# Loading order, value-row waits and gate rows at the start of a fused attention and local-attention kernel

## Chip, cores and metric

One core of one Trainium2 chip runs the whole program. The metric is the time of one execution in device microseconds (us); for the kernel before, the median of three executions without the profiler is 1298.11 us. Times inside the trace are counted from the start of the profiled execution's span.

## The reference, cut to what matters

`x` holds 8 batches of 512 tokens by 128 features. `c` gives per-batch shifts, scales and gates. Two blocks follow each other; the first (called A here) is a channel attention whose key and value rows are a plain reshape of the projected tokens, and the second (called B) is a two-layer local-attention network.

```python
mod = (silu(c) @ wmod).reshape(8, 6, 1, -1); sa, ca, ga, sb, cb, gb = mod[:, 0..5]
ga = sign(ga) * maximum(abs(ga), 0.25)          # gb likewise
h = layernorm(x) * (1 + ca) + sa
q, k, v = ((h @ W + bias).reshape(8, 16, 8, 512) for each of q, k, v)   # a row-major view: 16 heads, 8 channels, 512
attn = softmax(einsum('bhdt,bhds->bhts', k, v) * temperature)           # 512 x 512 per head
x = x + ga * einsum('bhdt,bhts->bhds', q, attn).reshape(8, 512, 128)
h = layernorm(x) * (1 + cb) + sb
x = x + gb * local_network(h)     # 2 layers: rotary, windowed attention of 8 heads, gated MLP
```

## The kernel before, in words

**Streams.** Work is cut into three streams of steps, and a table of letters for each engine (`ORDER`, merged by `merge`) sets in which order that engine issues them: `a` is block A for all 8 batches, `x` is block B for batches 0, 1, 2, 4, 6, and `y` is block B for batches 3, 5, 7. Stream `y` uses memory that A gives back, so it begins when A is done. A second table, `BANKS`, says which of the eight banks of matmul results each step takes. Every engine runs its list strictly in order, and semaphores hold the dependences.

**Block A, one batch.** TensorE (PE) projects the tokens to q, k and v (L410, L416). VectorE (DVE) adds the bias and splits k and v into a high and a low part (`a_split`, L1124 to L1131). Since the heads of the reference are a reshape across tokens, the parts go out to DRAM and come back as rows: `a_parts` (L649) writes the k parts to `k_scr` and the v parts to `v_scr`, four transfers of 256 KB each, and `a_rows` (L655) loads them back as `k_rows` and `v_rows`, one quarter of the heads after the other (`hh` = 0 to 3, 256 KB each). Quarter 0 is one transfer of 4 row groups; the other three quarters are two transfers each, of 3 and 1, 2 and 2, 1 and 3 row groups, so keys and values are seven transfers each. Then come 32 steps (`STEPS`): PE computes two 128 x 512 score tiles (`a_scores`, L429), DVE takes their row maxima (`a_max`, L1137), ScalarE (ACT) takes the exponentials (`a_exp`, L843), GpSimd (POOL) weighs the queries (L762) and PE multiplies by the exponentials (`a_values`, L438). PE issues scores two steps ahead (`LEAD`). During the steps of one batch the next batch is prepared (`PREP_AT`, `SPLIT_AT`): its v is split at step 17.

**Queues.** SP issues the loads, the parts, the rows and the final stores on its DMA queue, in list order; while SP waits for a semaphore, everything behind waits too. Batch 0 is special: ACT issues its value parts and value rows on its own queue (`values_first` L849, `values_first_in` L857), beside SP's key parts and key rows. After the key rows SP issues the seven other batches of x (`a_load`, L639) and the weights of block B (L636).

**Waits on rows.** All value rows of a batch count on one semaphore, `v_in`, and PE waits for all of them ahead of the first scores of a batch. Key rows have one semaphore for each quarter, `k_in[hh]`, awaited every 8 steps:

```python
if n == 0:
    passed(pe, v_in, (b + 1) * 16 * V_LOADS)
if n % (STEPS // HQ) == 0:
    passed(pe, k_in[hh], (b + 1) * 16 * K_LOADS[hh])
```

**Gates.** `gate_rows` (PE, L397) spreads the gate columns ga and gb of all batches over 128 partitions with 16 small matmuls in four groups, and `gates` (ACT, L864) copies the four results to `gate_bc`. Both stand ahead of the streams: PE does it before the first scores, ACT between issuing the value parts and the value rows. The first reader is the residual of batch 0 (`a_residual`, L1148).

Of the kernel before, what the change touches and what calls it, by code (L numbers as in the profile page):

```python
# [14 lines left out]
P = 128  # L15
# [31 lines left out]
K_LOADS = [1, 2, 2, 2]  # L47
V_LOADS = sum(K_LOADS)
# [17 lines left out]
        "aaaaaaaaaaaaaaaaaaaaaaaaaaaaaaaaaaaaaaaaaaaaaaaaaaaaaaaaaaxaxxxxxxxxxaaaaxxaaaaxaaaaxxxaaaaaxxxaaaaa"  # L66
        "xaaaxaaaaaaxaaxxaxxaaxxaxxxaaaxaaaxxxaaaaaaxaxaaxaaaaaaaaxaaaaaxaaxxxaaxxaaxaaaxaaaxaxxxxxxxxxxxaaaa"
        "xxaaxaxaaaaxxxxaaaaaaxaaaaaxxaxxxxaaaxaaaxxxaaxaxaaxaaaaxaaaaaxaaxaaxaaaaxaaxaxxaaxxxaaaaxaaaaaaxaaa"
        "aaaaaaxaaxaxxxxxxaaxaaxxxxxaaaaxxaaaaxaaaaaaaxxxxaaaaaaxaaxaxxxaaxaxaaaxaaxaxxaaaxaaaxxaaaxaaaxxaaaa"
        "xaaaaaaaxxxaaaxxaxxaaxaaaaaxxxxxxaaaxaaaxxxxxaaaxxaaxaaaaaaaxaaaaaaxaxaaxxxaaxaxaaxxaxxaaaaxaaxaxxaa"  # L70
        "aaaxxaaxxaaxaaaaaaaaxaaaaxaaaxaaxxxxxxaxaaxaaaaaaaaaaaaxaaaaxxxaxaaxxxaxaaxaaxaxaaxaxaaxaxaaaxaaaaax"
        "axxxaaaxaaaaaaaaaaxaxxxxxxxaxxxxxxyxxyyyyyxyyyyyyxyxxxxxxyxyyxyyxyxyyxyxxxxyxxyyyxyyyyxyxxyyxxyxyxyx"
        "xyxxyxxyxxxxyxyxxxyyyyxyyxxyxyyxyyxyyyyyyxyxxxxxxyxyyxyyyyyxyyxxxxxyyyyxyyyxyyyxxxyxyxyxyxyxxyxxxxxy"
        "xyyxyxxxxxxyyyxyxxyxxxxyxyyxyyyyyyyxyxxxxxxyxyyyxyxxxyxxyxxxxyyxyxyxyxyyyyyyyxyyyxxxxxyyyxyxyxxxyxxx"
        "xxxyxyyxxxyyyyyxxyyyyxyyyyyyyxyxxxxxxyxyyxyyyyyxyyxxxxxyyyyxyyyxxxyyxxyxyyyxyyxxxyxxxxxyxyyyxxxxxxyy"
# [17 lines left out]
    "ACT": (
        "aaaaaaaaaaaaaaaaaaaaaaaaaaaaaaaaaaaaaaaaxaxxaxaxxxxaxxxxaaaxxxaaaxxxxaxaaxxxaaaxaaxaaaaaaxxaxxxxxaax"
        "xaxxaxaxxaxaaaaxaaaaxaaaaaxaaxaxaaaaaaxaxxxaxxxxxxxxxaxaaxxxxaaxaaaxxxaxaaaaxxaaxxxxaaxxxxaaaaxxxxaa"
        "aaxaxaaaaaxaxaxaaaaxaaaaaaaaaaxaaaxxaxxaxxxaxxaxxxxaxaaxaaaxxxxaxaaaaxxaxxaaaaxxxaaxxxxaaxaxaxaxaxxa"
        "xaaaxaxaaaaxaaaxaaxaaaxaaaxaaxaxxxxxaxaxxxaxaxxaaaxxxxaaaxaaaaxaxaxxaaaxxaxxxaxaxaxxaxaaaxaxxaaaxxxa"
        "aaaaaaxaaxaxaaxaaaaaaxaaaaxaxaxaxxaxaxaxxxaxaaxxxaaxaaaxxxaxaxaaaxxxxaaaxaaaaaxxxxxaxxxxxxxxyxxyyyxy"
        "yyyyyxyyxyyxyyyxyyxyyyxyxyyxxyxxxyxyyxxyyyyxyxyyxyxxxyxyxyxyxxxxxyxxxyxxyxxxxyxxyxxyyyxyyyyxyyxyyxyy"
        "yyyyyyxyyyxxyyyxxxxyyxyyxyyyxyyxxyyxxxyyxxxxyxxxxyxxyxxxxxxyxxxxxxxxyxxyyyxyyyyxyyyxyyyxyyxxyxyxyxyy"  # L100
        "xxyxxxxxyyxyxyyyyyyxyyxyyyxyxxyyxxxxyyxxxyxxxxyxxxxyxxxxyxyyxyyyyyxyyyxyyxyyyyyyyyxyyyxxyyxxyxxyyxyy"
        "xyyxyyxxyxxyyxyyxxxyxxxxyxxxyxxxxxxxyxxxxxxxyxxyyyxyyyyyyyyxyyxyxyyyyyyyyyyxyyyyyyxyyxxyyxyyyyxxyyxx"
        "xyxxxyyxyxxxxxyxxxyxyxyxyyyyxyyyyxyxxyxxyyyyxxyxyyxyyxxyyyyyyxyyxyyyyyyxyyxxyxyyy"
    ),
    "POOL": (
        "aaaaaaaaaaaaaaaaaaxxaxxxaxxxxxaxxxaxxxaaaaaaxxxaxxaxxaaxaaaaaaaaaaxxxxxxxxaxxxxaxxxxaaaaaxxxaxxaxxax"
        "aaaaaaaaaaaaaxaxxxaxxxxxxaaxxaxxxxaaaaxxxaxaxaxaxxaaaaaaaaaaxxaxxaxxxxaxxxxaaaxxaxxaaxxxaaxxaaxxaxaa"
        "aaaaaaaaaaaxxaxxaxaxxxaxxxaxxxaxxaaaaaaxxxxaxxxxyyyyyyyyyyyyyyyyxxxyxyxyxyxxyxyxxxyxyxxxxxxxxxxxyyyy"
        "yyyyyyyyyyyyyyyxxyxyyxyxyxxxxxxxxxxxxxxxxxxxyyyyyyyyyyyyxyxyyxxyxxxxxyyxyxyxxyyxxxyyxxxxxxxxyyyyyyyy"
        "yyyyyyyyyyxyxyxyyxyxyxxxxxxxxxxxxxxxxxxxyyyyyyyyyyyyyyyyyyyyxyxyyyxxxxxxxxxxxxxxyxyxyyxyyyyyxyyxyyyy"  # L110
        "yxxxyyyyyyyy"
    ),
    "SP": (
        "aaaaaaaaaxaaaaaaaaaaaaxaaaaaaaxaaxaaaaaaaaaaaaxaaaaaaxaxyxxyxyyxxyxyyxyxy"
# [3 lines left out]
    "0123456012402402406240624013502350240240240240240240626450465060235013612460101350120235202450240246"  # L118
    "0235230524052046260240626460235023406432016064523046204523240304032406402545024560135135052402326052"
    "3206342060452046240624502350232501365205240240624024062646601062014161203513451034025401230420420460"  # L120
    "2460240642064406246013051034026402406612406106105130652010350241610235134640240624026460622402454024"
    "5523050246052401504204523052035203252104320346024024024502456052401522046134014512520425023560153052"
    "0520604603103101201210201023272106037507507607121012757012376501570637526037767073076027210431203052"
    "3125025010701767017672701516231231021070707027016207463740765407056745756076076561030125364301536473"
    "7167007670607170727671052750765017207607576750160274610150137523657624370720214203160123201376150676"
    "7060756061657270130130120707070130172130574053706570573674645435675750727061241234276076500177010717"
    "0712070621175017612321070602673047014601560106760707601500760761706706107207625672506726475041505345"
    "130640367126104760747065676765075076767010767"
# [8 lines left out]
def build(nc, x, wmod, wqkv1, wqkv, wo, w1, w2, cols_in, rows_in_, rotary, out):  # L137
    with ExitStack() as ctx:
# [129 lines left out]
        v_in, k_in = sem("v_in"), sems("k_in", HQ)  # L268
# [25 lines left out]
        credited = rot_sum + ss_ready + stored + [k_out, v_out, v_in, av_done, o_read] + k_in  # L294
# [85 lines left out]
        def _(pe):  # L380
# [9 lines left out]
            def gate_rows():  # L390
                pe.wait_ge(s_gcol, 1)
                for g in range(2):
                    for n in range(2):
                        bank, full = take(pe, ("gate", g, n))
                        for i in range(4):
                            c = g * B + 4 * n + i
                            last = pe.matmul(bank[:, D * i:D * (i + 1)], gate_col[:, 0, c:c + 1].broadcast_to([D, P]),  # L397
                                             ident[:], start=True, stop=True)
                        last.then_inc(full, 1)
# [234 lines left out]
        def _(sp):  # L634
# [773 lines left out]
```

## Time and profile before

| | us |
|---|---|
| median of 3 executions without the profiler | 1298.11 (1297.48 to 1302.26) |
| the profiled execution, whole time | 1305.42 |
| its span, first to last instruction | 1303.6 |
| PE, DVE, ACT, POOL busy in the span | 1065.7, 976.1, 923.0, 466.8 |

The profiled execution is 1.82 us longer than its span and 7.31 us longer than the median. Busy time is what an engine's instructions took; what it waited for is in views of its own: the waits (who waited for whom), the timeline (instructions in order of time, neighbours of one kind merged, with the idle time ahead of them and what ended it) and the windows (busy time of every engine, granted clock of PE and DMA activity in given stretches).

### The profile page before, as it was taken

Reading aid. Unit: us, or ns where it says so; the run is one execution under the profiler, and the core shown is the slowest. Engines: PE = TensorE matmul, PEld = TensorE weight load, DVE = VectorE, ACT = ScalarE, POOL = GpSimd, SP = SyncE. Lnnn points to the kernel's source line nnn. Section 1 sums busy time; section 2 is a strip of 40 time slices with the busy share of each in tenths; the row PEclk is TensorE's granted clock in tenths of the full one; section 3 lists DMA queues with packets and bytes.
Section 4 is the critical chain, followed back from the end, with each engine's and each line's share of the span. In section 5 each row is a group of like instructions: output and inputs, shape, how many; then the busy total and the mean of one; then the engine's idle time right before and its main releaser. Section 6 shows DMA issues by size and latency. Waiting matters only on the chain. (4 is left out here: it accounts for less than half of the span.)

```text
span 1303.6 us, 23771 instructions
## 1 busy us (share of the span) xinstructions
PE 1065.7 (82%) x8124; PEld 530.6 (41%) x8124; DVE 976.1 (75%) x1985; ACT 923.0 (71%) x2782; POOL 466.8 (36%) x537
## 2 busy tenths in 40 slices
PE   4078878988878789878888889898888988888987
PEld 3021334334323433343234356455446455534463
DVE  3096988897788789787996875876795688677755
ACT  1087689879777987797888587486568566766684
POOL 3000332052004312320142573455285266354660
PEclk8575889988888999698788999989999989999999
DMA  4612031211310402113001011011011011010110
GB/s 153 193 62 75 1 117 43 72 52 36 99 40 16 128 17 94 40 36 102 27 7 24 0 30 29 1 37 30 9 29 30 2 37 30 9 29 1 30 30 17
DMA packets 24647, 59.15 MB, mean 45 GB/s; under 512 B 2832, under 2 KB 3024, under 8 KB 23376
## 3 DMA queue, kind: packets, MB, share of 16 engines
q1 hardware_dynamic: 23394, 55.53, 14.4%
q10 hardware_dynamic: 1134, 2.10, 0.5%
q8 instruction: 67, 1.10, 0.3%
q14 instruction: 52, 0.43, 0.1%
HBM read 23.98 MB, written 18.87 MB: 33 GB/s over the span
## 5 line engine op out<-in xcount | busy, mean ns | idle before, releaser
L843 ACT ACTIVATE E<-psum,neg_max 128x512 f32<-128x512 f32 x512 | 348.3, 714 | 100.0 <-DVE neg_max L1137 77.5
L1137 DVE TENSOR_REDUCE neg_max<-psum 128x2 f32<-128x1024 f32 x256 | 306.9, 1213 | 86.4 <-PE psum L429 85.3
L776 POOL TENSOR_TENSOR work<-work,rot_work 128x512 f32<-128x512 f32 x128 | 162.7, 1272 | 183.5 <-DVE rot_work L1206 182.8
L429 PE MATMUL psum<-v_rows,k_rows 32*128 32x512 f32 x512 | 137.2, 556 | 99.6 <-ACT E L843 45.8
L484 PE MATMUL psum<-wqkv_sb,hs 128*128 128x512 f32 x384 | 195.7, 636 | 11.5 <-DVE rot_work L1206 3.8
L939 ACT ACTIVATE rot_work<-psum,neg 128x128 f32<-128x128 f32 x512 | 184.3, 407 | 26.4 <-DVE neg L1228 18.5
L789 POOL TENSOR_TENSOR rot_work<-rot_work,rz 128x512 f32<-128x512 f32 x128 | 133.2, 1042 | 186.4 <-DVE rz L1233 186.4
L762 POOL TENSOR_TENSOR qz<-qT,rz 128x32 f32<-128x32 f32 x128 | 31.2, 245 | 397.4 <-DVE rz L1141 393.6
L438 PE MATMUL psum<-E,qz 128*32 128x512 f32 x1024 | 164.2, 718 | 0.0
L429 PEld LDWEIGHTS psum<-v_rows,k_rows 32*128 32x128 f32 x512 | 54.7, 205 | 253.5 <-issue 127.3
L784 POOL TENSOR_TENSOR work<-work,rn 128x512 f32<-128x512 f32 x128 | 134.2, 1062 | 29.4 <-DVE rn L1091 29.3
L939 ACT ACTIVATION_READ_ACCUMULATOR rot_work<-psum,neg 128x1 f32 x512 | 124.8, 247 | 0.0
L843 ACT ACTIVATION_READ_ACCUMULATOR E<-psum,neg_max 128x1 f32 x512 | 118.6, 232 | 0.0
L1228 DVE TENSOR_REDUCE neg<-psum 128x4 f32<-128x512 f32 x128 | 85.8, 679 | 42.5 <-PE psum L509 42.2
L911 ACT ACTIVATE rot_work<-psum 128x512 f32<-128x512 f32 x128 | 76.9, 603 | 52.8 <-PE psum L484 37.1
L491 PE MATMUL psum<-ident,work 128*128 128x128 f32 x512 | 89.2, 312 | 29.4 <-POOL work L784 14.0
L519 PE MATMUL psum<-ident,rot_work 128*128 128x128 f32 x512 | 83.4, 289 | 28.6 <-POOL rot_work L789 20.7
L484 PEld LDWEIGHTS psum<-wqkv_sb,hs 128*128 128x128 f32 x384 | 66.7, 197 | 96.3 <-issue 41.4
L559 PE MATMUL psum<-work,w_sb 128*128 128x512 f32 (+1 forms) x192 | 99.4, 645 | 6.7 <-ACT work L954 4.3
L1202 DVE TENSOR_TENSOR work<-psum,rot 128x512 f32<-128x512 f32 x128 | 87.3, 682 | 19.4 <-ACT rot_work L911 19.0
L491 PEld LDWEIGHTS psum<-ident,work 128*128 128x128 f32 x512 | 64.7, 158 | 75.0 <-POOL work L784 44.4
L949 ACT ACTIVATE prT<-psum 128x512 f32<-128x512 f32 x128 | 80.6, 640 | 12.6 <-PE psum L530 10.7
(121 smaller groups left out, 1671.6 us busy)
## 6 DMA issues: line engine op xcount, KB each, us to landing
work<-v_al SPq DMA_DIRECT2D x16, 512.0 KB, 4.4
work<-v_al SPq DMA_DIRECT2D x16, 384.0 KB, 6.2
k_scr<-hi SPq DMA_DIRECT2D x16, 256.0 KB, 2.9
k_scr<-lo SPq DMA_DIRECT2D x16, 256.0 KB, 3.4
v_scr<-hi SPq DMA_DIRECT2D x14, 256.0 KB, 3.1
v_scr<-lo SPq DMA_DIRECT2D x14, 256.0 KB, 3.4
k_rows<-k_scr SPq DMA_DIRECT2D x16, 192.0 KB
v_rows<-v_scr SPq DMA_DIRECT2D x14, 192.0 KB
```

The costliest lines, as they stand in the source:

```text
L429: pe.matmul(bank, k_rows[r:r + 32, hh, P * j:P * (j + 1)], v_rows[r:r + 32, b % 2, hh, :], start=True, stop=True).then_inc(full, 1)
L438: last = pe.matmul(O_BANK[32 * q:32 * q + 32, :], qz[:, hh, j % QZ_SLOTS, q, :], E[:, (b * NG + g) % E_RING, q, :], start=(g == 0), stop=( ...
L484: pe.matmul(bank, hs[s][:, P * i:P * (i + 1)], wqkv_sb[:, l, INNER * c:INNER * (c + 1)], start=True, stop=True).then_inc(full, 1)
L491: last = pe.transpose(bank[:, P * p:P * (p + 1)], qk[s][:, i, w, P * p:P * (p + 1)], ident[:])
L559: pe.matmul(bank[0:CH[c]], w1_sb[:, l, o:o + CH[c]], h2T[s], start=True, stop=True).then_inc(full, 1)
L776: pool.tensor_tensor(qk[s][:, i, w, :], qk[s][:, i, w, :], sinp[s][:, n % 2, :], ALU.add).then_inc(rot_sum[s], 1)
L784: pool.tensor_tensor(v, v, rn[s][:, i, w, :].unsqueeze(2).broadcast_to([P, H, DH]), ALU.mult).then_inc((q_ready, k_ready)[w][s], 1)
L789: pool.tensor_tensor(pr[s][:, u % PR_SLOTS], pr[s][:, u % PR_SLOTS], rz2[s][:, u, :].unsqueeze(2).broadcast_to([P, 4, 2 * W]), ALU.mult).t ...
L843: act.activation(E[:, (b * NG + g) % E_RING, 2 * half + m, :], pair[:, m], ACT.Exp, bias=neg_max[:, n, m:m + 1], accum_out=z[:, n, m:m + 1 ...
L939: last = act.activation(pr[s][:, u % PR_SLOTS, w, :], bank[:, 2 * W * w:2 * W * (w + 1)], ACT.Exp, bias=neg2[s][:, u, w:w + 1], accum_out= ...
L1137: dve.tensor_reduce(neg_max[:, n, :], pair, AX.X, ALU.max, negate=True).then_inc(max_ready, 1)
L1202: dve.tensor_tensor(qk[s][:, i, w, :].rearrange("p (h d) -> p h d", h=H), bank.rearrange("p (h d) -> p h d", h=H), rot[:, l, i, w, 0, :].u ...
```

## The change

Five things change.

1. SP issues the loads of x for batches 1 to 7 right after the first loads, ahead of the k parts of batch 0.
2. SP waits for all value rows of batch 0 before it issues the weights of block B.
3. `v_in` becomes four semaphores, one for each quarter of heads; PE waits at every eighth step for that quarter's values and keys only. `rows_landed` and `rows_in` replace the old waits and `a_rows`; the transfers themselves keep their sizes and their order.
4. The gates move into stream `a`: one group of four matmuls and one copy after each of the steps 16, 18, 20 and 22 of batch 0 (`GATES_AT`).
5. All five `ORDER` tables and `BANKS` are new (PE and ACT have four more `a` each).

```diff
-K_LOADS = [1, 2, 2, 2]
-V_LOADS = sum(K_LOADS)
+GATES_AT = [16, 18, 20, 22]
+
+PIECES = [[(q, n, (q + hh) % HQ) for q, n in ((0, HQ - hh), (HQ - hh, hh)) if n] for hh in range(HQ)]
...
     "SP": (
-        "aaaaaaaaaxaaaaaaaaaaaaxaaaaaaaxaaxaaaaaaaaaaaaxaaaaaaxaxyxxyxyyxxyxyyxyxy"
+        "aaaaaaaaxaaaaaaaaaaaaaxaaaaaaxaaxaaaaaaaaaaaaaxaaaaaaxaxyxxyxyyxyxxyyxyxy"
     ),
...
-        v_in, k_in = sem("v_in"), sems("k_in", HQ)
+        v_in, k_in = sems("v_in", HQ), sems("k_in", HQ)
...
+        def rows_landed(eng, s, b, hh):
+            passed(eng, s[hh], 16 * len(PIECES[hh]) * (b + 1))
+
+        def rows_in(eng, dst, scr, hh, landed):
+            for q, m, r in PIECES[hh]:
+                eng.dma_start(dst[32 * r:32 * (r + m)].bitcast(F32),
+                              scr[q:q + m, hh].rearrange("q t d s -> q (t d) s")).then_inc(landed[hh], 16)
...
-            def gate_rows():
+            def a_gates(g, n):
                 pe.wait_ge(s_gcol, 1)
-                for g in range(2):
-                    for n in range(2):
-                        bank, full = take(pe, ("gate", g, n))
...
-                if n == 0:
-                    passed(pe, v_in, (b + 1) * 16 * V_LOADS)
                 if n % (STEPS // HQ) == 0:
-                    passed(pe, k_in[hh], (b + 1) * 16 * K_LOADS[hh])
+                    rows_landed(pe, v_in, b, hh)
+                    rows_landed(pe, k_in, b, hh)
...
+                        if b == 0 and n in GATES_AT:
+                            a_gates(*divmod(GATES_AT.index(n), 2))
                             yield
...
             a_project(0, "v")
-            gate_rows()
             a_scores(0, 0)
...
             for l in range(L):
                 load(rot[:, l], rotary, s_rot)
+            for b in range(1, B):
+                a_load(b, x_loaded)
             a_parts(0, 0)
             for hh in range(HQ):
                 a_keys_in(0, hh)
-            for b in range(1, B):
-                a_load(b, x_loaded)
+            for hh in range(HQ):
+                rows_landed(sp, v_in, 0, hh)
             load(wqkv_sb[:], wqkv)
...
             values_first()
-            gates()
             values_first_in()
             merge([a_stream(), b_stream(0), b_stream(1)], ORDER["ACT"])
```

**SP at the start of the program.** The rows are SP's transfers from the rotary tables to the first weights of block B, with the semaphores that each waits for; `hi` and `lo` are the split parts, `x_sb` is x on chip, `wqkv_sb` with 3072 columns is the first weight of block B. Before:

```order
L636 DMA rot<-in_rotary 128x1024 x2
L649 DMA k_scr<-hi 16x8x512 [waits k_in3,k_in2,k_parts,k_in1,k_in0]
L649 DMA k_scr<-hi 16x8x512
L649 DMA k_scr<-lo 16x8x512 x2
L655 DMA k_rows<-k_scr 128x1x512 [waits k_out]
L655 DMA k_rows<-k_scr 96x1x512
L655 DMA k_rows<-k_scr 32x512
L655 DMA k_rows<-k_scr 64x1x512 x2
L655 DMA k_rows<-k_scr 32x512
L655 DMA k_rows<-k_scr 96x1x512
L639 DMA x_sb<-in_x 128x512 x7
L636 DMA wqkv_sb<-in_wqkv 128x3072
```

And in the change, over the same stretch:

```order
L644 DMA rot<-in_rotary 128x1024 x2
L647 DMA x_sb<-in_x 128x512 x7
L655 DMA k_scr<-hi 16x8x512 [waits k_parts]
L655 DMA k_scr<-hi 16x8x512
L655 DMA k_scr<-lo 16x8x512 x2
L361 DMA k_rows<-k_scr 128x1x512 [waits k_out]
L361 DMA k_rows<-k_scr 96x1x512
L361 DMA k_rows<-k_scr 32x512
L361 DMA k_rows<-k_scr 64x1x512 x2
L361 DMA k_rows<-k_scr 32x512
L361 DMA k_rows<-k_scr 96x1x512
L644 DMA wqkv_sb<-in_wqkv 128x3072 [waits v_in2,v_in3,v_in1,v_in0]
```

The seven loads of x have moved from behind the key rows to ahead of the k parts, and the weights wait for the value rows.

**ACT ahead of the first exponentials.** The rows go from the last value part to the first exponentials (`E`); `gate_bc` is the copy of the gates. Before:

```order
L849 DMA v_scr<-lo 16x8x512
L864 ACTIVATE gate_bc<-psum 128x512 x4
L857 DMA v_rows<-v_scr 128x1x512
L857 DMA v_rows<-v_scr 96x1x512
L857 DMA v_rows<-v_scr 32x512
L857 DMA v_rows<-v_scr 64x1x512 x2
L857 DMA v_rows<-v_scr 32x512
L857 DMA v_rows<-v_scr 96x1x512
L843 ACTIVATE E,z<-psum,neg_max 128x512 x6
```

In the change the seven value-row transfers still stand ahead of the first exponentials, and the copies of the gates are found later:

```order
L851 DMA v_scr<-lo 16x8x512
L361 DMA v_rows<-v_scr 128x1x512
L361 DMA v_rows<-v_scr 96x1x512
L361 DMA v_rows<-v_scr 32x512
L361 DMA v_rows<-v_scr 64x1x512 x2
L361 DMA v_rows<-v_scr 32x512
L361 DMA v_rows<-v_scr 96x1x512
L845 ACTIVATE E,z<-psum,neg_max 128x512 x6
```

```order
L845 ACTIVATE E,z<-psum,neg_max 128x512 x10
L861 ACTIVATE gate_bc<-psum 128x512
L845 ACTIVATE E,z<-psum,neg_max 128x512 x4
L861 ACTIVATE gate_bc<-psum 128x512
L845 ACTIVATE E,z<-psum,neg_max 128x512 x4
L861 ACTIVATE gate_bc<-psum 128x512
L845 ACTIVATE E,z<-psum,neg_max 128x512 x4
L861 ACTIVATE gate_bc<-psum 128x512
L845 ACTIVATE E,z<-psum,neg_max 128x512 x24
```

The four copies have moved from one block ahead of the value rows to single places between exponentials of batch 0.

**SP during batch 1.** The rows are the preparation of batch 2 (`k_scr`, `v_scr`, `v_rows`) and the first shift of block B's values for stream `x` (`work<-v_al`, L683 and L684 in both). Before:

```order
L649 DMA k_scr<-lo 16x8x512 x2
L649 DMA v_scr<-hi 16x8x512 [waits v_parts,v_in]
L649 DMA v_scr<-lo 16x8x512
L649 DMA v_scr<-hi 16x8x512
L649 DMA v_scr<-lo 16x8x512
L683 DMA work<-v_al 64x2048 [waits free4]
L684 DMA work<-v_al 64x1536
L655 DMA v_rows<-v_scr 128x1x512 [waits v_out]
```

And in the change:

```order
L655 DMA k_scr<-lo 16x8x512 x2
L683 DMA work<-v_al 64x2048 [waits free2]
L684 DMA work<-v_al 64x1536
L655 DMA v_scr<-hi 16x8x512 [waits v_in3,v_in2,v_parts,v_in1,v_in0]
L655 DMA v_scr<-lo 16x8x512
L655 DMA v_scr<-hi 16x8x512
L655 DMA v_scr<-lo 16x8x512
L361 DMA v_rows<-v_scr 128x1x512 [waits v_out]
```

The shift, which waits for a result of block B, now stands ahead of the value parts of batch 2. The same exchange is made once more, for batch 5.

## Rows read from the trace of the kernel before

**Rows 1.** The page, part 1: busy time, share of span, instructions.

```profile
PE 1065.7 (82%) x8124; PEld 530.6 (41%) x8124; DVE 976.1 (75%) x1985; ACT 923.0 (71%) x2782; POOL 466.8 (36%) x537
```

**Rows 2.** Windows: length, busy per engine (instructions), PE clock, DMA share, GB/s.

```profile
10.00:20.00 10.00, 5.28 (x22) 3.68 (x20) 4.79 (x10) 1.47 (x2) 6.28 (x12) 0.94 0.06 13
30.00:40.00 10.00, 0.00 (x0) 0.00 (x0) 0.00 (x0) 0.00 (x0) 0.00 (x0) 0.50 0.41 145
40.00:50.00 10.00, 0.00 (x0) 0.00 (x0) 0.00 (x0) 0.00 (x0) 0.00 (x0) 0.50 0.69 188
50.00:60.00 10.00, 0.00 (x0) 0.00 (x0) 0.00 (x0) 0.00 (x0) 0.00 (x0) 0.50 0.93 301
```

**Rows 3.** Waits, 0 to 75 us: total us, times, longest.

```profile
PE psum L429 <- DMA v_rows<-v_scr: 35.7, 1, 35.7
```

**Rows 4.** Timeline, PE and ACT, 20 to 65 us: start, duration, instructions.

```profile
20.79 6.10 PE L397 MATMUL psum<-ident,gate_col 128*128 128x128 f32 x32 [4.38 <-DVE gate_col L1076]
...
26.92 0.60 ACT L864 ACTIVATE gate_bc<-psum 128x512 f32<-128x512 f32 x1 [0.30 <-PE psum L397]
26.93 13.64 ACTq L857 DMA_DIRECT2D v_rows<-v_scr  x7
...
62.60 1.22 PE L429 MATMUL psum<-v_rows,k_rows 32*128 32x512 f32 x6 [35.71 <-DMA v_rows<-v_scr]
...
64.78 0.69 ACT L843 ACTIVATE E<-psum,neg_max 128x512 f32<-128x512 f32 x1 [37.26 <-DVE neg_max L1137]
```

**Rows 5.** Timeline, SP's issues, 10 to 50 us, and the first reader of the rotary tables.

```profile
11.29 0.73 POOL L746 TENSOR_TENSOR rot<-rot,rows 128x256 f32<-128x256 f32 x1 [5.97 <-DMA rot<-in_rotary]
...
18.20 1.43 SPq L649 DMA_DIRECT2D k_scr<-hi  x2
...
24.81 7.41 SPq L655 DMA_DIRECT2D k_rows<-k_scr  x7
...
32.27 14.26 SPq L639 DMA_DIRECT2D x_sb<-in_x  x7
46.57 1.49 SPq L636 DMA_DIRECT2D wqkv_sb<-in_wqkv  x1
```

**Rows 6.** Timeline, handover from batch 0 to batch 1, SP and PE.

```profile
94.28 0.52 SPq L649 DMA_DIRECT2D v_scr<-hi  x1
...
99.59 5.50 SPq L655 DMA_DIRECT2D v_rows<-v_scr  x7
...
118.64 0.79 PE L429 MATMUL psum<-v_rows,k_rows 32*128 32x512 f32 x2 [4.86 <-DMA k_rows<-k_scr]
```

**Rows 7.** The page, part 5, the row maxima: xcount | busy us, mean ns | idle.

```profile
L1137 DVE TENSOR_REDUCE neg_max<-psum 128x2 f32<-128x1024 f32 x256 | 306.9, 1213 | 86.4 <-PE psum L429 85.3
```

**Rows 8.** Timeline, PE, first matmul that belongs to block B.

```profile
134.13 1.09 PE L477 MATMUL psum<-ident,rot_work 128*128 128x128 f32 x4 [2.16 <-DVE rot_work L1095]
```

**Rows 9.** Windows of 4 us in the later steps of batch 0.

```profile
88.00:92.00 4.00, 3.65 (x28) 1.80 (x24) 4.00 (x5) 3.44 (x11) 0.24 (x1) 1.00 0.68 215
92.00:96.00 4.00, 3.25 (x22) 0.81 (x22) 3.93 (x7) 3.03 (x10) 0.24 (x1) 1.00 0.27 73
...
104.00:108.00 4.00, 4.00 (x16) 1.11 (x14) 2.93 (x4) 3.48 (x11) 0.24 (x1) 0.50 0.27 95
```

**Rows 10.** Waits of PE, whole span: the two costliest after the start.

```profile
PE psum L429 <- ACT E L843: 45.8, 66, 2.6
...
PE psum L519 <- POOL rot_work L789: 20.7, 29, 2.8
```

**Rows 11.** Timeline, SP and PE, handover from batch 1 to batch 2.

```profile
177.47 0.52 SPq L649 DMA_DIRECT2D v_scr<-hi  x1
...
181.91 0.49 SPq L683 DMA_DIRECT2D work<-v_al  x1
182.45 0.60 SPq L684 DMA_DIRECT2D work<-v_al  x1
...
205.27 0.50 PE L429 MATMUL psum<-v_rows,k_rows 32*128 32x512 f32 x2 [0.71 <-ACT E L843]
```

More of the change, by code:

```diff
@@ L71 @@
[L71 to L75, printed above, removed]
@@ new lines @@
+        "aaaaaxaaaaxaxxxxxxaaxxxxaxaaaxaaaxxaaaaxaaxxxxaaaaaxaaxaaaxxaaaaaaaaaaaaaaaaaaaaaxxxaaxxaxxxaaaxxxaa"
+        "xaxaaaaaaxaaaaaaxaaxaxxxxxaaaaaxaaaaaxxxxxxaaaaaxaxxxxxaaxaaaxxaaaxaaaaxxxxaaxaaaxaxaaxxxaxxaaaaaaaa"
+        "xaaaaxxxaaaaaaaxxxaaaxaxaaaxaaaaaaxaxxxxxxaxaaxaaaaaaaaaaaaxaaxxxxxxxxaaxaaaxxxaaaaaxxxaaxaxaxaxaaaa"
+        "axaaaaaaaaaaaaaaaaaaaxaxaxxxxxxxyxxxyxyxxyxyyxyyxyyyyyxxxxxxxyyyxyyyxyyxyxyxxxxxxxxyyxyyyxxyyyyxyxyx"
+        "yxxxyxyxyxxxxyxxxxxyxyyxxxyyyyyxxyyyxyyyyyyyxyxyxxxxxyxyyxyyyyyxyyxxxyxyxyyyxyyxyyyxxxxyyyxyxyxxyxxx"
@@ L92 @@
+        "yyyyyyyyyxyyxyxyyyyxxyxyxyyyxyxxxxxxyyyxxyxyyyyyyyyyyyxyxxyxxxxxxxyyyxxyxxyyyxyxxyyxyyyxyxyyyyxyxxyx"
+        "yxyyyxxyxxxyyyyy"
     ),
     "ACT": (
[L94 to L97, printed above, removed]
@@ L117 @@
 BANKS = (
[L118 to L128, printed above, removed]
+    "0123424024024062406240135023550224602640240240240240266450465060154302540531046120352035135025306430"
+    "2413502401260420350130253024601351002461245604620602460234501356120416242052304620645235024602454023"
+    "4023603160352032012046204661306303052032502402402460245010230461364205405301643024530135024502401351"
+    "3513513502406163501205324045206241264261401360363025302460230451305123450203603105302562350240624540"
+    "2342035013501345024601235204246024066235462454024024024504235425626402345052304134530235023503503503"
+    "5035070765204124032170176701767201163761762076707612140230121034261540152175476560701031031073140176"
+    "7065126502101020171612107065420120710707070130712650274624673243475632346734737376027061245704202343"
+    "2107120120701702030147237503125012103012032350756370267346750237027107607070762375656754670702702670"
+    "7670761706012076070707570152707027372157432736276727672367324376575756076502757507170637265760176017"
+    "6017546705076076050772650240105741075675076010760105074665130576345675767576754630670624701257407325"
+    "024756246303721521050123210012302323010210767"
 )
@@ L388, in modulation @@
                 last.then_inc(full, 1)
-            def gate_rows():
+            def a_gates(g, n):
                 pe.wait_ge(s_gcol, 1)
-                for g in range(2):
-                    for n in range(2):
-                        bank, full = take(pe, ("gate", g, n))
[L395 to L399, printed above, removed]
+                bank, full = take(pe, ("gate", g, n))
+                for i in range(4):
+                    c = g * B + 4 * n + i
+                    last = pe.matmul(bank[:, D * i:D * (i + 1)], gate_col[:, 0, c:c + 1].broadcast_to([D, P]),
+                                     ident[:], start=True, stop=True)
+                last.then_inc(full, 1)
             def a_transpose(b):
@@ L650, in a_parts @@
                                  part[:, n].rearrange("p j f -> p (j f)").bitcast(F32)).then_inc((k_out, v_out)[n], 16)
-            def a_rows(dst, scr, hh, landed):
-                for q in ((0, HQ),) if hh == 0 else ((0, HQ - hh), (HQ - hh, HQ)):
-                    r = 32 * ((q[0] + hh) % HQ)
-                    sp.dma_start(dst[r:r + 32 * (q[1] - q[0])].bitcast(F32),
-                                 scr[q[0]:q[1], hh].rearrange("q t d s -> q (t d) s")).then_inc(landed, 16)
             def a_values_in(b):
@@ L854, in values_first_in, with a_gates @@
                 for hh in range(HQ):
-                    for q in ((0, HQ),) if hh == 0 else ((0, HQ - hh), (HQ - hh, HQ)):
-                        r = 32 * ((q[0] + hh) % HQ)
-                        act.dma_start(v_rows[r:r + 32 * (q[1] - q[0]), 0, hh].bitcast(F32),
-                                      v_scr[q[0]:q[1], hh].rearrange("q t d s -> q (t d) s")).then_inc(v_in, 16)
-            def gates():
-                for g in range(2):
-                    for n in range(2):
-                        bank, free = see(act, ("gate", g, n))
-                        act.activation(gate_bc[:, g, 4 * n:4 * n + 4, :], bank.rearrange("p (b f) -> p b f", b=4),
-                                       ACT.Copy).then_inc(free, 1)
+                    rows_in(act, v_rows[:, 0, hh], v_scr, hh, v_in)
+            def a_gates(g, n):
+                bank, free = see(act, ("gate", g, n))
+                act.activation(gate_bc[:, g, 4 * n:4 * n + 4, :], bank.rearrange("p (b f) -> p b f", b=4),
+                               ACT.Copy).then_inc(free, 1)
             def a_stream():
@@ L871, in a_stream @@
                         yield
+                        if b == 0 and n in GATES_AT:
+                            a_gates(*divmod(GATES_AT.index(n), 2))
+                            yield
                         if b + 1 < B:
```

77 lines of the change are left out of this document (39 added, 38 removed).

## Prediction

> **What bounds the kernel now.** I read the page first. PE is busy 82% of the span, DVE 75%, ACT 71% [rows 1]: no engine is full, so the time lies in waits, and the question is in which stretch. The windows of 10 us show it. From 30 to 60 us every compute engine is at 0.00 and only the DMA works [rows 2]. The list of waits names the cause: one wait of PE, 35.7 us long, for the value rows [rows 3]. It is the largest single wait that PE has.
>
> The timeline then shows how this start is built. PE does the gate matmuls from 20.79 us, and its first score matmul comes at 62.60; ACT's first exponential comes at 64.78, 2.18 us later, by way of the row maximum [rows 4]. ACT begins to issue the value rows at 26.93 and is occupied with these seven issues for 13.64 us, to 40.57 [rows 4]. SP issues the key rows from 24.81, then the seven loads of x from 32.27 to 46.53, then the weights [rows 5]. So x (7 x 256 = 1792 KB) and weights (1536 + 512 + 682 + 384 = 3114 KB) travel while the last value rows are still under way, and PE waits for the last of them though its first eight steps read only quarter 0.
>
> **The change, part by part.** *What the rows need alone.* In batch 1 SP issues all value rows (1024 KB) from 99.59 and then the first key quarter (256 KB) on one queue, and PE gets its scores at 118.64 after a wait for those keys [rows 6]: 1280 KB in 19.05 us, 67.2 KB/us. The same pieces move in batch 0, on two queues. From 24.81 to 26.93 the keys run alone (142 KB). From then on I let the two queues share equally, which is an assumption: value quarter 0 (256 KB) has landed when 142 + 2 x 256 = 654 KB have moved, 9.7 us after 24.81, at 34.5. The later quarters follow when 1024, 1536 and 2048 KB have moved: 40.0, 47.7 and 55.3 us. Bounds for quarter 0: if all keys went first, (1024 + 256) / 67.2 = 19.05 us, at 43.9; if values did not share at all, 26.93 + 256 / 67.2 = 30.7.
>
> *First term, the start.* With a semaphore per quarter PE may start at 34.5, and ACT could take an exponential 2.18 us later, at 36.7. But in the change ACT's seven issues still stand ahead of its first exponential, and they hold it until 40.57 [rows 4]. Without another price I take 40.57. Against 64.78 that is **-24.2 us**. Ends: the same seven issues took SP 5.50 us in batch 1 [rows 6]; then ACT is free at 32.4, the landing binds, and the gain is 64.78 - 36.7 = 28.1. With quarter 0 at 43.9 the gain is 64.78 - 46.1 = 18.7. I take the middle value since its row is the very instruction, at this place.
>
> *Do later quarters stop the steps?* One step cannot take less than a row maximum, 1.213 us [rows 7]. PE needs quarter 1 for step 8 and runs some three steps ahead, so not before 40.57 + 5 x 1.2 = 46.6 (landed 40.0); quarters 2 and 3 not before 56.3 and 66.0 (landed 47.7 and 55.3). Nothing.
>
> *x early.* The DMA is at a share of 0.06 from 10 to 20 us [rows 2], and the rotary tables ahead of x have landed by 11.29 [rows 5]. 1.84 MB at 301 GB/s take 6.1 us, to 17.4; the key parts are issued at 18.20 [rows 5]. Cost 0. At the 188 GB/s of the window from 40 to 50 us it would be 21.0, and the parts up to 2.8 us late.
>
> *Weights late.* SP now waits until about 55.3, and 3.19 MB at 301 GB/s end at about 66. Block B needs them for the matmul that ran at 134.13 [rows 8], moved up by 24 to about 110: 44 us of cover. Behind the weights in SP's list stand the key parts of batch 1, wanted at about 64; they may land 2 us late, but their rows are issued only behind the value rows of batch 1, whose parts come at 94.28 - 24 = 70. Nothing.
>
> *Gates.* Before, 6.10 us of PE and four copies of 0.60 us on ACT lay in the wait and cost nothing [rows 4]. Now they lie between steps 16 and 23 of batch 0. There DVE is the fullest engine (4.00 and 3.93 of 4 us, ACT 3.44 and 3.03), and a little later PE is at 4.00 of 4 with a granted clock of 0.50 [rows 9]. What decides the next batch, though, is the value split at step 17: the rows of batch 1 go from there, and PE waits 4.86 us for them at the end [rows 6]. The three gate groups after step 17 cost 3 x 6.10 / 4 = 4.6 us of PE at that clock and 1.8 us of ACT, and the 4.86 us hide them. Only the group of step 16 can delay the split, by its 0.60 us copy. I take **+0.6**; ends 0 and, were the cover gone, 6.1.
>
> *The new order.* SP now places the first shift of block B's values ahead of the value parts of batch 2; before, the parts were issued at 177.47 and the shift at 181.91 [rows 11]. On PE the new list also puts the transposes that the shift waits for ahead of batch 2's value projection, so the two moves belong together. For the rest of the tables I know no direction and take **0**. For its size I go by PE's waits in the streams, 45.8 and 20.7 us [rows 10]: an order that makes them a tenth to a seventh better or worse is worth 7 to 9 us.
>
> *Sum.* -24.2 + 0.6 = -23.6 us. The profiled execution goes from 1305.42 to 1281.8 us. The median of the runs without the profiler lies 7.31 us below it, so 1298.11 becomes **1274.5**. With the order's share the forecast's own range is 1268 to 1281.
>
> **The rivals.** *A, ACT is not held.* The long issues of the value rows may come from SP's loads of x beside them (32.27 to 46.53, [rows 5]), which are gone; for it speaks the 5.50 us of batch 1 [rows 6]. Against it: the first of ACT's issues lie before 32.27 and the keys remain beside them. Then -28.1 + 0.6 = -27.5: 1270.6. Chance 0.20. A rule that leads here stands in the Trainium skill, "DMA: Bandwidth & Descriptors", section "Issuing engines are not separate DMA queues": issuing from several engines saves only sequencer time, "which is usually small relative to the DMA itself". By that rule ACT would be free soon after 26.93; the 13.64 us at that place [rows 4] do not agree, the 5.50 us [rows 6] do.
>
> *B, quarter 0 is late.* The key rows, issued first, fill the DMA ahead of the values, which land at 43.9. Gain 18.7 - 0.6 = 18.1: 1280.0. Chance 0.07. Against it speaks that the two have queues of their own.
>
> *C, part is given back at handovers.* In batches 2 and 5 SP waits for block B before the value parts. The shift's second issue ended at 183.05, 5.6 us after the parts of before [rows 11], and batch 2's first scores follow the rows closely (205.27). Two times 5.6 = 11.2: 1285.7. Chance 0.14. Against: the transposes were moved up as well.
>
> *D, slower.* Every later handover becomes what batch 1's is, a wait of PE for key rows that queue behind all value rows of the batch. The place is step 0 of batches 2 to 7, six in all. At 5.6 us each it is 33.6 us: 1308.1. It decides from 5.0 us each on, since 23.6 + 6.5 = 30.1 us must be lost. For it speaks that batch 1 has 4.86 us of it [rows 6]; against it, that batch 2 waited for ACT, not for rows, and 0.71 us only [rows 11]. Chance 0.04.
>
> **How the numbers follow.** The forecast has a chance of 0.55. The time is that of the forecast. The range is 1263 (A with an order 7.6 us better) to 1287 (C with 1 us more). Half a per cent is 6.5 us, about what a measurement of this kernel can tell from no change. Faster by more, under 1291.6, are the forecast, A, B and most of C: 0.93. The rest of C with a poor order lands within 0.5%: 0.03. Slower is D: 0.04.
>
> **What would show it.** In the profile after, PE's wait for value rows ends between 33 and 38 us, and ACT's seven issues end near 40 with the first exponential right behind. If they end near 33 it is A. The first scores of batch 1 come at about 95 (118.64 - 23.6), still after a wait for key rows, shorter by some 4 us than 4.86. The loads of x end before 18 us, the weights near 66. Long waits of PE for key or value rows at later batches would show C or D. The forecast is wrong if the first exponential comes at 40 and the end does not move with it: then the new order is the cause.

## The result, and the profile after

The changed kernel takes 1292.09 us (median of 20 executions, 1285.3 to 1298.33); the kernel before, on the same chip, 1297.92 (20 executions, 1295.09 to 1307.11). The ratio is 0.9954, 95% interval 0.9935 to 0.9973: 5.8 us faster, where 23.6 were forecast. The profiled executions differ by more, 1305.42 against 1291.28 us, since that of before was a long one of its kind (7.5 us above its median) and that of after is not (0.8 below).

The start of the changed kernel, in its timeline (start, duration, engine, line, instruction, idle time ahead and what ended it; SPq and ACTq are DMA issues):

```profile
4.02 4.17 SPq L647 DMA_DIRECT2D x_sb<-in_x  x7
...
17.89 1.25 SPq L655 DMA_DIRECT2D k_scr<-hi  x2
...
25.16 7.56 SPq L361 DMA_DIRECT2D k_rows<-k_scr  x7
26.96 12.97 ACTq L361 DMA_DIRECT2D v_rows<-v_scr  x7
...
37.04 1.22 PE L435 MATMUL psum<-v_rows,k_rows 32*128 32x512 f32 x6 [19.75 <-DMA v_rows<-v_scr]
37.90 2.36 DVE L1136 TENSOR_REDUCE neg_max<-psum 128x2 f32<-128x1024 f32 x2 [17.42 <-PE psum L435]
40.03 0.69 ACT L845 ACTIVATE E<-psum,neg_max 128x512 f32<-128x512 f32 x1 [25.42 <-DVE neg_max L1136]
...
55.14 0.37 SPq L644 DMA_DIRECT2D wqkv_sb<-in_wqkv  x1
...
94.13 0.79 PE L435 MATMUL psum<-v_rows,k_rows 32*128 32x512 f32 x2 [5.60 <-DMA k_rows<-k_scr]
...
109.49 1.12 PE L486 MATMUL psum<-ident,rot_work 128*128 128x128 f32 x4
...
148.74 0.49 SPq L683 DMA_DIRECT2D work<-v_al  x1
149.28 0.60 SPq L684 DMA_DIRECT2D work<-v_al  x1
151.43 0.55 SPq L655 DMA_DIRECT2D v_scr<-hi  x1
```

The first exponential has moved from 64.78 [rows 4] to 40.03, the first scores of batch 1 from 118.64 [rows 6] to 94.13, the first matmul of block B from 134.13 [rows 8] to 109.49: each 24.5 to 24.8 us earlier. So the whole gain of the start is still there at 110 us; the end has moved by 14.1 us in these two executions and by 5.8 in the medians. The loss lies behind that point. To find its place I cut the execution at two points that every version has: the start of the first row maximum (37.90 here) and the end of the last residual of block A (L1151 of batch 7). What lies between is called block A, what follows is called the rest. Two windows each (length, then busy time and instructions of PE, weight loads, DVE, ACT, POOL, the granted clock, DMA share, GB/s), first the kernel before:

```profile
63.50:707.70 644.20, 535.51 (x3566) 220.01 (x3564) 537.44 (x975) 525.09 (x1571) 161.76 (x246) 0.87 0.17 55
707.70:1303.60 595.90, 514.83 (x4488) 297.44 (x4488) 428.74 (x975) 392.13 (x1202) 294.67 (x266) 0.95 0.09 21
```

Then the changed kernel:

```profile
37.90:679.30 641.40, 536.99 (x3446) 223.37 (x3444) 530.00 (x966) 519.85 (x1537) 156.69 (x241) 0.84 0.19 62
679.30:1289.50 610.20, 519.88 (x4640) 299.72 (x4640) 429.69 (x985) 401.03 (x1241) 300.47 (x271) 0.96 0.08 20
```

Block A begins 25.6 us earlier and is 2.8 us shorter, and the rest is 14.3 us longer. The counts say something of why: 4640 matmuls in the rest, not 4488. The new tables have done 152 matmuls fewer by the end of block A. Counted in the letters ahead of each engine's last `a`, 211 steps of stream `x` are done there on PE, not 218; 194 on DVE, not 204; 201 on ACT, not 207; 112 on POOL, not 116. In the rest there is no block A beside block B, and the 152 matmuls have to go through there.

### The profile page after: what moved, and what is told of

It reads as the page before. It is cut to its first block and busy times, and to the rows that moved or that the text cites. A ratio compares the mean times of both kernels' runs of the same rounds, so it can differ in the third digit from the quotient of the medians.

```text
span 1289.5 us, 23800 instructions
## 1 busy us (share of the span) xinstructions
PE 1067.0 (83%) x8124; PEld 531.1 (41%) x8124; DVE 969.4 (75%) x1985; ACT 924.2 (72%) x2782; POOL 467.4 (36%) x537
## 3 DMA queue, kind: packets, MB, share of 16 engines
q1 hardware_dynamic: 23394, 55.53, 14.3%
## 5 line engine op out<-in xcount | busy, mean ns | idle before, releaser
L444 PE MATMUL psum<-E,qz 128*32 128x512 f32 x1024 | 168.0, 734 | 0.0
L845 ACT ACTIVATION_READ_ACCUMULATOR E<-psum,neg_max 128x1 f32 x512 | 115.6, 226 | 0.0
L500 PE MATMUL psum<-ident,work 128*128 128x128 f32 x512 | 90.9, 320 | 22.6 <-POOL work L786 13.2
```

The source lines that it names most:

```text
L444: last = pe.matmul(O_BANK[32 * q:32 * q + 32, :], qz[:, hh, j % QZ_SLOTS, q, :], E[:, (b * NG + g) % E_RING, q, :], start=(g == 0), stop=( ...
L500: last = pe.transpose(bank[:, P * p:P * (p + 1)], qk[s][:, i, w, P * p:P * (p + 1)], ident[:])
L845: act.activation(E[:, (b * NG + g) % E_RING, 2 * half + m, :], pair[:, m], ACT.Exp, bias=neg_max[:, n, m:m + 1], accum_out=z[:, n, m:m + 1 ...
```

## The experiments

Four theories were tested. **O**: the new tables cost what the start gains. **S**: the start's gain is absorbed later whatever the tables are. Within O, **L**: the new tables cost time because they leave steps of block B over for the rest. **P**: their own order behind block A is the worse one. Diffs are against the changed kernel, and "tables" are `ORDER` and `BANKS`. Each ratio is to the kernel before on the same chip; e1 to e4 shared one chip, e5 to e8 a second, e9 to e12 a third, e13 to e15 a fourth.

**e1: the new start under the tables of before.** The gates stay where they were, since those tables have no letters for them. Of the exchanged tables and `BANKS` one line, SP's, is shown; the loop over `a_gates` stands in ACT's list too.

```diff
-GATES_AT = [16, 18, 20, 22]
+GATES_AT = []
...
-        "aaaaaaaaxaaaaaaaaaaaaaxaaaaaaxaaxaaaaaaaaaaaaaxaaaaaaxaxyxxyxyyxyxxyyxyxy"
+        "aaaaaaaaaxaaaaaaaaaaaaxaaaaaaaxaaxaaaaaaaaaaaaxaaaaaaxaxyxxyxyyxxyxyyxyxy"
...
+            for m in range(4):
+                a_gates(*divmod(m, 2))
```

> The three edits of the start (x first, weights behind the value rows, a semaphore per quarter) with the order and bank tables of before, and the gates ahead of the streams as before. The first exponential should come at about 40 us under every theory. Theory O (the new tables and what they move cost some 18 us, and the start's gain of 24 to 25 us stands): 1274, between 1270 and 1280. Theory S (the gain is absorbed later whatever the tables are, since the streams keep a pace of their own): 1292, within 3.

Measured: 1282.18 us (1281.77 to 1284.22), before 1304.39: ratio 0.9832 (0.9813 to 0.9850), a gain of 22.2 us, nearly the forecast's 23.6. The time itself lies above theory O's 1270 to 1280, since the kernel before takes 1304.39 us on this chip and not 1298. e8 repeated it on another chip:

> The first experiment's kernel again, beside the changed kernel on one chip: 1282 under theory O, within 2 of the fifth experiment's kernel.

Measured: 1281.24 against 1305.79, ratio 0.9806 (0.9786 to 0.9826), a gain of 24.5 us. The start's gain arrives at the end in full when the order is the old one. S falls.

**e2: the old start under the new tables.**

```diff
+                if n == 0:
+                    for h2 in range(HQ):
+                        rows_landed(pe, v_in, b, h2)
...
-            for b in range(1, B):
-                a_load(b, x_loaded)
             a_parts(0, 0)
...
-            for hh in range(HQ):
-                rows_landed(sp, v_in, 0, hh)
+            for b in range(1, B):
+                a_load(b, x_loaded)
```

> The new tables and the gates inside the stream, with the start of before (x behind the keys, weights not waiting, PE waits for all value rows of a batch). The first exponential should come at about 64 us. Theory O: 1316, between 1310 and 1320. Theory S: as before, 1298 within 4.

Measured: 1317.61 us, ratio 1.0101 (1.0078 to 1.0124): 13.2 us slower than before, where theory O had 18. The windows of its profile:

```profile
64.50:704.50 640.00, 539.85 (x3446) 222.79 (x3444) 529.26 (x965) 518.98 (x1537) 156.40 (x241) 0.84 0.18 56
704.50:1314.60 610.10, 519.51 (x4640) 299.22 (x4640) 430.43 (x985) 400.83 (x1241) 300.44 (x271) 0.96 0.08 20
```

With the start of before, block A is 4.2 us shorter than in the profile of before and the rest 14.2 longer: the same loss at the same place, without the edits of the start. The gates are inside the stream here too, since the new tables hold their letters. (PE's wait for value rows is 47.1 us here: the gate matmuls no longer lie in it.) O holds.

**e3 and e4: the start, taken apart.** Both have the tables of before and the gates ahead. e3 keeps a semaphore for each quarter, but x and weights are issued as before:

```diff
-            for b in range(1, B):
-                a_load(b, x_loaded)
             a_parts(0, 0)
...
-            for hh in range(HQ):
-                rows_landed(sp, v_in, 0, hh)
+            for b in range(1, B):
+                a_load(b, x_loaded)
```

e4 moves x and weights, but PE waits for all value rows:

```diff
+                if n == 0:
+                    for h2 in range(HQ):
+                        rows_landed(pe, v_in, b, h2)
...
-                    rows_landed(pe, v_in, b, hh)
```

> Tables of before, gates ahead of the streams; only the semaphores per quarter are kept, x and weights travel as before. Value quarter 0 should land at 35 to 37 us and the first exponential come at about 40, but x has landed only at about 51 us, and DVE, which takes the statistics of batch 1 after step 1, waits some 8 us for it: a gain of 15 to 17 us at batch 1 under theory O (1281 to 1283), and 1292 to 1298 under S.

> Tables of before, gates ahead of the streams; x first and weights behind the value rows, but PE waits for all value rows of a batch. They should land at about 55 us, the first exponential come at about 57: a gain of 7 us, 1291 under theory O, 1295 to 1298 under S.

Measured: e3 1305.53, ratio 1.0003 (0.9987 to 1.0019), so nothing; e4 1299.31, ratio 0.9965 (0.9945 to 0.9985), a gain of 5 us where 7 were expected. The expectation for e3 missed. Its first exponential does come at 40.88, but the wait for x of batch 1, which the expectation put at some 8 us, is 23.6 us in DVE's list of waits to 125 us (total, times, longest):

```profile
DVE neg_max L1138 <- PE psum L435: 30.6, 10, 17.8
DVE stats L1081 <- DMA x_sb<-in_x: 23.6, 1, 23.6
```

DVE stops until 64.54, not 51, and the first scores of batch 1 come at 117.70, hardly before the 118.64 of [rows 6]. So the two edits are worth 0 and 5 us alone and 22 together: quarters let the steps begin at 40, and only x loaded early lets them go on.

e3 also answers rival A. Its ACT issues, with the seven loads of x beside them from 33.28:

```profile
27.35 13.43 ACTq L361 DMA_DIRECT2D v_rows<-v_scr  x7
33.28 14.84 SPq L649 DMA_DIRECT2D x_sb<-in_x  x7
```

13.43 us with x beside them, 12.97 in the changed kernel with x long done.

**e5 and e6: the gates inside the stream, and the changed kernel beside it.** e5 is the changed kernel with the tables of before, to which four letters on PE and ACT and four banks are added; e6 is the changed kernel itself. e5 against e1, without the four letters:

```diff
-GATES_AT = []
+GATES_AT = [16, 18, 20, 22]
...
-            for m in range(4):
-                a_gates(*divmod(m, 2))
```

> The three edits of the start, the tables of before, and the gates inside the stream at steps 16, 18, 20 and 22 of batch 0 (four letters more on PE and ACT, the four gate banks of the changed kernel). It differs from the first experiment (gates ahead of the streams, 1282) by the gates alone, and from the changed kernel by the tables alone. If the gates cost what the prediction says: 1283 (plus 0 to 1). If the gates are what gives the gain back: 1292.

> The changed kernel itself, beside the others on one chip, since the first experiments ran on another chip than it. Theory O: 1292, ten to sixteen us above the kernel with the tables of before.

Measured: e5 1282.07, ratio 0.9814 (0.9791 to 0.9836), 0.8 us above e8 on the same chip, and the intervals overlap: the gates inside the stream cost and gain nothing that the medians show. e6 1292.28, ratio 0.9873 (0.9844 to 0.9902). The pair differs in nothing but the tables: 10.2 us.

**e9 to e11: the weights, and the pair once more.** e9 is e5 without SP's wait ahead of the weights, e10 is e5, e11 the changed kernel.

```diff
-            for hh in range(HQ):
-                rows_landed(sp, v_in, 0, hh)
             load(wqkv_sb[:], wqkv)
```

> The fifth experiment's kernel (edits of the start, tables of before, gates inside) without SP's wait for the value rows ahead of the weights of block B: they are issued right behind the key rows, from about 33 us. They then travel beside the value rows of batch 0, the last of which lands some 5 to 8 us later, near 62; but PE wants quarter 3 only at step 24, near 80 us. If the later quarters have the room that the prediction gives them: no change to the fifth experiment's kernel, 1282 within 2. If the weights' move is a part of the gain: some us slower, up to 1289.

> The fifth experiment's kernel again, as the reference on this chip: 1282.

> The changed kernel on this chip: 1292 under theory O, whatever the chip gives the kernel before.

Measured: e9 1271.6 (1269.37 to 1274.62), ratio 0.9794 (0.9773 to 0.9816), the fastest median of e9 to e12 and ahead of both kernels; e10 1275.36, ratio 0.9817 (0.9785 to 0.9848); e11 1283.71, ratio 0.9891 (0.9865 to 0.9916). That weights wait for the value rows is no part of the gain. The tables cost 8.3 us here (e11 less e10). The times expected for e9, e10 and e11 (1282, 1282, 1292) were set for the chip before and missed by 7 to 10 us; the kernel before is 6.9 us shorter on this one.

**e7 and e12: the new tables up to the end of block A, the old ones behind it.** The steps left over (7 of PE, 10 of DVE, 6 of ACT, 4 of POOL) stand at the beginning of the rest, then comes the order of before with its banks. PE's table at that place:

```diff
-        "axaaaaaaaaaaaaaaaaaaaxaxaxxxxxxxyxxxyxyxxyxyyxyyxyyyyyxxxxxxxyyyxyyyxyyxyxyxxxxxxxxyyxyyyxxyyyyxyxyx"
+        "axaaaaaaaaaaaaaaaaaaaxaxaxxxxxxxxxxxxxyxxyyyyyxyyyyyyxyxxxxxxyxyyxyyxyxyyxyxxxxyxxyyyxyyyyxyxxyyxxyx"
```

> The changed kernel, whose tables are those of the change up to the end of block A; there the rows of stream x that the old tables had already done by then follow (7 on PE, 10 on DVE, 6 on ACT, 4 on POOL), and then the old tables' tail. In the profiles block A ends 3 us earlier with the new tables and the tail after it takes 13 us longer. Theory L (the tail is longer for the rows left over, some 1.1 us for a PE row): 8 us longer than with the old tables, a total of 1287. Theory P (the new tail is poor in itself by all 13 us, and the rows left over cost nothing of their own): 1279 to 1280. If both, in between or as the changed kernel, 1290.

> The seventh experiment's kernel again, for a second profile of its tail: the first one is of an execution at a granted clock of 0.888. Theory P (the order of the new tail is what costs): a tail of 597 to 601 us behind the end of block A, where the changed kernel has 610, and 1282 in all. Theory L: a tail of 605 and 1287.

Measured: e7 1282.51, 9.8 us below e6 on its chip; e12 1284.14, the same as e11 on its own (1283.71). Both times lie between those of L (1287) and P (1279 to 1282). Set against the changed kernel, the two medians contradict each other; the profiles do not: the rest takes 606.4 and 607.9 us, 3.7 and 2.1 less than in the changed kernel on the same chip (610.1 in e6, 610.0 in e11). The windows of e12:

```profile
38.00:680.50 642.50, 540.79 (x3446) 222.39 (x3444) 530.12 (x965) 519.33 (x1537) 155.35 (x241) 0.84 0.19 61
680.50:1288.40 607.90, 519.31 (x4640) 301.30 (x4640) 432.77 (x986) 400.10 (x1242) 299.51 (x271) 0.95 0.08 21
```

Most of what the rest has grown by is there with the old order behind block A, and both rests lie above L's 605, far from P's 597 to 601. That speaks for L; but it doesn't say whether the steps left over do it, or block A's new order some other way.

**e13 to e15: steps left over under the old tables.** e13 is e5 with the last steps of stream `x` ahead of the end of block A put behind it; in PE's table that is one letter (the diff is against e5):

```diff
-        "aaaxaxxxaaaxaaaaaaaaaaxaxxxxxxxaxxxxxxyxxyyyyyxyyyyyyxyxxxxxxyxyyxyyxyxyyxyxxxxyxxyyyxyyyyxyxxyyxxyx"
+        "aaaxaxxxaaaxaaaaaaaaaaxaaxxxxxxxxxxxxxyxxyyyyyxyyyyyyxyxxxxxxyxyyxyyxyxyyxyxxxxyxxyyyxyyyyxyxxyyxxyx"
```

> The kernel of e5 (the start and the gates of the change, the tables of before with four letters more) with one edit: the last rows of stream x that stand ahead of the end of block A on PE (7), DVE (8), ACT (5) and POOL (3) go behind it, so that as many of PE's rows are left for the rest as in the new tables (211 done by then, not 218). Everything behind keeps the order and the banks of before. Theory L (the new tables cost time because they leave rows of block B over for the rest): the rest grows from 594 to 597 us to 601 to 605, block A gets shorter by 0 to 3 us, and the time is 4 to 9 us above e14 on this chip. Theory P (the new tables' own order behind block A is the worse one, the number of rows left is not the point): the rest stays within 2 us of 594 to 597 us, and the time within 3 us of e14.

> The same kernel as e5, on this chip beside e13 and e15. Both theories: a rest of 594 us, and a time 20 to 25 us below the kernel before on this chip.

> The changed kernel, on this chip beside e13 and e14. Both theories: a rest of 610 us, and a time 8 to 10 us above e14.

Measured: e13 1275.16 (1272.55 to 1277.07), ratio 0.9816 (0.9789 to 0.9844); e14 1271.3 (1268.81 to 1272.8), ratio 0.9786 (0.9758 to 0.9813), 27.2 us below its before, more than the 20 to 25 expected; e15 1288.56 (1279.35 to 1296.32), ratio 0.9922 (0.9897 to 0.9947), 17.3 us above e14 where 8 to 10 were expected. The windows of e14:

```profile
38.70:675.80 637.10, 526.12 (x3598) 220.91 (x3596) 536.84 (x975) 525.41 (x1575) 161.33 (x246) 0.89 0.19 62
675.80:1269.50 593.70, 510.90 (x4488) 294.40 (x4488) 428.65 (x975) 391.59 (x1202) 294.39 (x266) 0.95 0.09 21
```

Of e13:

```profile
38.00:672.70 634.70, 525.27 (x3450) 218.44 (x3448) 533.67 (x967) 518.49 (x1540) 157.09 (x242) 0.88 0.19 62
672.70:1275.20 602.50, 518.63 (x4638) 300.42 (x4636) 431.91 (x984) 398.89 (x1238) 298.56 (x270) 0.95 0.09 21
```

And of e15:

```profile
38.70:673.90 635.20, 533.66 (x3446) 219.85 (x3444) 529.49 (x966) 518.20 (x1537) 156.21 (x241) 0.85 0.19 62
673.90:1283.60 609.70, 519.58 (x4640) 299.47 (x4640) 429.87 (x985) 400.74 (x1241) 300.12 (x271) 0.96 0.08 20
```

e13 leaves as many of PE's steps over as the new tables (4638 matmuls in the rest) and changes nothing else: the rest grows from 593.7 to 602.5 us, by 8.8, inside L's 601 to 605, and block A shrinks by only 2.4. The time is 3.9 us above e14, 0.1 short of L's 4 to 9 and outside P's 3; of five executions each, the longest of e14 (1272.8) is as long as the shortest of e13 (1272.55). So a part of the loss is shown to be the steps left over. They cost 8.8 us in the rest, and block A gives back only about a quarter of that. What counts for the time is the sum of the two, since moving the steps also moves the point between block A and the rest: 6.4 us in the profiles and 3.9 in the medians, of the 17.3 that the new tables cost on this chip.

## Why the prediction was wrong

**The start term held.** PE's wait for value rows ends at 37.04 (forecast 34.5, and 33 to 38 as the test), ACT's seven issues at 39.93 (26.96 + 12.97; forecast 40.57), the first exponential comes at 40.03, 0.1 us after them (the view counts issuing as idle time and names the row maximum, which was done before). The issues bind, not the landing, but by little: the first of the two row maxima that begin at 37.90 takes half of their 2.36 us, to 39.1, so with ACT free the term would be about 25.7 us and not the 28.1 of rival A. By the Trainium skill, "DMA: Bandwidth & Descriptors", section "Issuing engines are not separate DMA queues", an issuing engine's time is "usually small relative to the DMA itself"; the trace disagrees at this place, where ACT spent 12.97 us on seven issues of 1024 KB in all, which had landed by 55.14 (SP's weights wait for them), 28.2 us after the first was issued. With the old tables the term comes out in the time: -22.2, -24.5, -23.7, -23.5 and -27.2 us (e1, e8, e5, e10, e14) against a forecast sum of -23.6.

**x early** was right as a cost (the key parts go out at 17.89, not later than the 18.20 of [rows 5]), but the prediction gave it no part in the gain. It is a condition of it: without it the quarters gain nothing (e3). **The weights** cost and gain nothing that shows (e9, 3.8 us below e10 with overlapping intervals). **Later quarters**: the prediction's sum left the 142 KB of keys out for quarters 1 and 2, which by its own assumption land at 42.2 and 49.8 and not at 40.0 and 47.7; the steps that read them, at 46.6 and 56.3, still come later. The quarters stop nothing that shows: the first scores of batch 1 come 54.1 us after the first exponential (94.13 less 40.03), before 53.9 (118.64 less 64.78). **Gates**, +0.6: measured +0.8 (e5 less e8), less than such medians tell, so the agreement is no proof of the cover that the prediction named. That the handover's key wait would shrink by 4 us was not so: it is 5.60 in the changed kernel's profile and 3.29 to 5.63 in other profiles of e5 to e15 that show it with the early start, where 4.86 stood before.

**The new order is the step that failed**: "For the rest of the tables I know no direction and take **0**", with a size of 7 to 9 us either way (a tenth to a seventh of the 66.5 us is 6.7 to 9.5, and the forecast's own range took 6.5). On three chips the changed kernel stands 10.2, 8.3 and 17.3 us above the same kernel with the old tables, and e2 13.2 us above the kernel before. In the profiles of the three pairs the spans differ by 16.6, 14.6 and 14.1 us, the rests by 16.4, 16.5 and 16.0. The size was taken from PE's waits in the streams, as if an order could only change how well neighbours overlap. What the tables changed as well was how much of block B is done beside block A. That stands in the letters: ahead of the last `a`, 7, 10, 6 and 4 steps fewer. The price of this in the rest could have been worked out before: PE's table of before has 534 steps behind that point, 595.9 us long, so 1.12 us a step and 7.8 us for seven, which e13 puts at 8.8. It is the part of the loss whose cause is shown.

The rest of the changed kernel is 16.0 us longer than that of e14 (609.7 less 593.7). Of these, 8.8 are the steps left over (e13). Between 2.1 and 3.7 are the new order of the rest itself, theory P's share (e11 less e12, e6 less e7). What is left, 3.5 to 5.1, comes with the further steps left over on the other engines (10, 6 and 4, where e13 left 8, 5 and 3) or with block A's new order; these two were not separated. The two smaller shares are about as large as what else moves a rest: it is 593.4 to 597.5 us in the nine profiles that keep the order of before behind block A and the same steps left over. Against the 16.0 stands a block A shorter by 1.9 us, which makes the 14.1 by which the two spans differ.

The prediction's own test said: "The forecast is wrong if the first exponential comes at 40 and the end does not move with it: then the new order is the cause." That is the case. **The rivals**: A falls, ACT is held as long without x (12.97 us) as with it (13.43); B falls, quarter 0 is there at 37.04, not 43.9; C looked at the order, but at SP's list and the handovers: SP's shift of block B does stand ahead of the value parts of batches 2 and 5, but those of batch 2 go out at 151.43, 26.0 us earlier than before, and those of batch 5 at 400.21 (before 427.79), so nothing is given back there; D falls, its 33.6 us of waits are not in the profile after (PE's waits for key rows are 10.7 us in three places, 5.60 of them at batch 1, so 5.1 at all later handovers together).

**What stays open.** The changed kernel gains 5.8, 13.5, 15.2 and 10.0 us over the kernel before beside it (the result, e6, e11, e15), nowhere the 23.6. Beside the runs of the result no kernel with the new start and the old tables ran, so what its missing 17.8 us consist of is known from the later runs only. There the tables cost 10.2, 8.3 and 17.3 us of the median, but 16.6, 14.6 and 14.1 in the profiles; as the executions of e5, e6, e10 and e11 spread over 9 to 14 us, a part of that difference may be scatter. The rest has one length in all profiles of a kernel (below), which points to block A for what varies. There the new tables go with a lower granted clock (0.83 to 0.86 in seven profiles, against 0.87 to 0.89 in nine of ten with the old order in block A; the tenth is e3 with 0.84). The waits did not grow: under the new tables PE is idle in block A for 8.5, 2.2 and 9.4 us less (e6 against e5, e11 against e10, e15 against e14). Its matmuls took longer: it is busy for 9.1 us more, 0.5 less and 7.5 more, with 152 matmuls fewer. So what block A saves in work and in waits is in good part spent again where the clock is lower; why it is lower no run tells. The counterpart of e13, the new tables with their steps brought forward, was not tried.

## What to carry to other kernels

Where two streams are merged by a written order, first count how far each stream is at the point where the other ends, and price the difference by what one step costs after that point: in e13 seven steps that were no longer hidden beside the other stream cost 8.8 us behind it, and the other stream gave 2.4 back. When an edit and a regenerated schedule come together, forecast them apart, and give the schedule the larger uncertainty. A wait that is removed by smaller pieces may only move to the next input that is late, as in e3; ask of each input of the next batch when it lands.

## What the runs showed of the hardware that was not expected

The rest has a length that belongs to the kernel, on whichever chip: 610.2, 610.1, 610.0 and 609.7 us in the four profiles of the changed kernel (the first, e6, e11 and e15), 593.7, 593.5 and 593.7 in the three of e5, e10 and e14, on three chips, 597.4 and 597.5 in those of e1 and e8, on two. Block A of the same profiles varies: 633.4, 635.2, 641.4 and 643.4 us in the four of the changed kernel, at a granted clock of 0.86, 0.85, 0.84 and 0.83, and 636.1 to 642.8 in e5, e10 and e14. So nearly all of the spread between these profiles lies in block A, and in the changed kernel it goes with the granted clock. Whole executions fit this: the shortest of the twelve of e15 takes 1279.35 us at a mean clock of 0.907, the longest 1296.32 at 0.891. A kernel's median moves with the chip (that of before was 1297.9, 1304.4, 1305.8, 1298.9 and 1298.5), so times were set against each other on one chip only, and across chips only the lengths of the rest.
